# Moving the staging copy behind the copy-back and the store on ScalarE in the last stage of a four-layer graph network

## The chip, the cores and the metric

One core of one Trainium2 chip runs the whole kernel. The metric is device time in microseconds of that core, median of several runs. The core has TensorE (PE, with its weight loads PEld), VectorE (DVE), ScalarE (ACT), GpSimd (POOL) and SyncE (SP), and 16 DMA engines that they share.

## The reference, cut to what matters

Four graph layers follow each other on 6250 nodes of 128 features and 100000 edges, sorted by destination. The change is in the last one, the maximum over a node's incoming messages:

```python
x_src = x[src]
for r in range(num_edge_rels):
    hr = x_src @ weight[r] + bias[r]
    msg = jnp.where((rel == r)[:, None], hr, msg)
agg = jax.ops.segment_max(msg, dst, num_segments=num_nodes)
deg = jax.ops.segment_sum(jnp.ones_like(dst, jnp.float32), dst, num_segments=num_nodes)
agg = jnp.where((deg > 0)[:, None], agg, jnp.zeros((), x.dtype))
h = x @ weight[-1] + bias[-1] + agg
```

The destinations are drawn as `6250 * uniform ** 2`, so low nodes have many edges and high nodes few.

## The kernel before, in words

Ahead of the last stage, the products of all nodes with the four relation weights stand in `y_tab` in HBM. The last stage (the last block of the program, L2700 to L2913) gathers one row of `y_tab` for each edge. The sorted edges are cut into 112 groups of 896 (`GE`, 7 x 128), the nodes into 49 blocks of 128. The unit of work is a **step**: one pair of a group and a block that has edges in it. There are 160 steps (`SN`), 112 + 49 - 1. Groups of many-edged blocks make one step each; towards the end most groups reach over a block's border and make two.

What each engine does:

- POOL issues seven indirect DMAs a group into a ring of eight groups (`RG`), and for each group that has landed raises `group_landed`. A slot is free again once SP has seen the last step of its group staged (`group_freed`).
- ACT runs `body(i)`, L2896, for each step. First `window_values` reads three registers from a table. Then `stage_group(i + 2)` (L2875) waits until the group of step i + 2 has landed, and copies it from the ring into one of two buffers. `load_mask(i + 2)` (L2881) waits for the scan of step i and issues the DMA of the 128 x 896 mask. `keep_back(i)` (L2886) waits for the transposes back of step i and copies them out of PSUM. `store(i - 2)` (L2891) waits for the block's sum on DVE and for the store before it, and issues the DMA to `out`.
- PE runs in each body: `turn(i + 1)` (L2839), seven transposes of the staged edges; `select(i - 1)` (L2854), seven fp32 products that pick each node's last edge (they count as 14 instructions); `back(i)` (L2846), seven transposes of the scanned edges. `turn` needs the staging copy, `select` the copy of `keep_back`, `back` the scan.
- DVE runs in each body: `scan(i)` (L2782), a running maximum along the edges, which needs the transposed edges and the mask; `add(i - 2)` (L2804); the carry to the next step (L2786, L2788); `build(i)` (L2794), the selection matrix.

Each engine takes its instructions strictly in the order in which the program lists them, and that order is written out by hand; only semaphores tie the engines together. `walk_steps` (L686) calls the bodies: the first four and the last ones unrolled, those between in a hardware loop of two steps a turn.

Of the kernel before, what the change touches and what calls it, by code (L numbers as in the profile page):

```python
# [123 lines left out]
def build(nc, a, out):  # L124
    assert QL % 2 == 0 and NT % NG == 0 and GN % RG == 0
    groups = NT // NG
    with ExitStack() as ctx:
# [221 lines left out]
        def wait_apart(engine, sem, value):  # L349


            engine.wait_ge(sem, value)
            engine.sem_inc(passed, 1)  # L353
# [311 lines left out]
        def after(engine, c, n):  # L665

            if not (isinstance(n, int) and n <= 0):
                engine.wait_ge(c.sem, c.past(n))

        def inside(s):  # L670
            return not isinstance(s, int) or 0 <= s < SN

        def loaded_values(kind, at, bounds):

            why = "the walk tables are made on the chip from counts below these bounds"
            _, values = nc.values_load_multi_w_load_instructions(at, engines=(kind,), skip_runtime_bounds_check_because=why)
            return [nc.s_assert_within(value, low, high, skip_runtime_bounds_check_because=why)
                    for value, (low, high) in zip(values, bounds)]

        def window_values(kind, table, w, first, bounds):  # L680

            last = first + len(bounds)
            at = table[0:1, w, first:last] if isinstance(w, int) else table[0:1, bass.ds(w, 1), first:last].rearrange("o w k -> o (w k)")
            return loaded_values(kind, at, bounds)

        def walk_steps(engine, body):  # L686

            for i in range(-1, 4):
                body(i, i % 2)
            with engine.Fori(2, SN // 2 - 1) as pair:  # L690
                for b in range(2):
                    body(pair * 2 + b, b)
            for i in range(SN - 2, SN + 4):
                body(i, i % 2)
# [695 lines left out]
        with nc.Block() as block:  # L1390
# [58 lines left out]
            def _(dve):  # L1449
# [203 lines left out]
                def body(w):  # L1653
                    here, next_here = fine_here(w), fine_here(w + 1)
                    if next_here:
                        steps = window_step.of(dve, w + 1, 11)
                        tile, _, back = window_values(mybir.EngineType.DVE, walk_rows1, w + 1, 3 * QW, AHEAD1)
                    if here:
                        starts = window_values(mybir.EngineType.DVE, walk_rows1, w, 0, STEP1)
                    for q in range(fine_steps(w)):  # L1660
                        if here:
                            build(w * QW + q, q % 2)
                            weigh(w * QW + q, q % 2, starts[q], partial(mark, w + 1, tile) if next_here and q == QW - 1 else None)
                            if q == 0:
                                factor(w)
                        if next_here:
                            if q == 3:
                                run(w + 1, steps)
                            if q == 4:
                                link(w + 1, steps, tile, back)  # L1670
                            if q == 5:
                                top(w + 1, steps)
                            if q == 6:
                                score(w + 1, steps, tile)
                            if q == QW - 1 and not here:
                                mark(w + 1, tile)
                        if here:
                            if q == 0:
                                if not (isinstance(w, int) and w == 0):
                                    add(w - 1, QW - 1)  # L1680
                            else:
                                add(w, q - 1)
# [592 lines left out]
        with nc.Block() as block:  # L2275
# [31 lines left out]
            def _(dve):  # L2307
# [142 lines left out]
                def body(w):  # L2450
# [14 lines left out]
                    if next_here:  # L2465
                        tile, _, back = window_values(mybir.EngineType.DVE, walk_rows, w + 1, 4 * WT, AHEAD2)
                        run(w + 1, steps)
                        chain(w + 1, steps, tile, back)
# [228 lines left out]
        with nc.Block() as block:  # L2697
# [172 lines left out]
            @block.scalar  # L2870
            def _(act):
                def stage_group(s, b, start, need):
                    after(act, edge_turned, s - 1)
                    wait_apart(act, group_landed.sem, group_landed.past(need))
                    nc.scalar.copy(staged_t[b].rearrange("p (t d) -> p t d", d=D),  # L2875
                                   ring[:, bass.ds(start, GT * RW)].rearrange("p (t w) -> p t w", w=RW)[:, :, 0:D]
                                   ).then_inc(edge_staged.sem, 1)

                def load_mask(s, b, need):
                    after(act, edge_scanned, s - 1)  # L2880
                    act.dma_start(mask_t[b], cut_row[0:1, bass.ds((need - 1) * GE, GE)].broadcast_to([P, GE])).then_inc(mask_loaded[b].sem, 16)  # L2881

                def keep_back(s, b):
                    after(act, edge_back, s + 1)
                    after(act, block_summed, s - 1)
                    nc.scalar.copy(kept_t[b], back_ps).then_inc(edge_kept.sem, 1)  # L2886

                def store(s, j):
                    after(act, block_added, s)
                    after(act, block_stored, s * 16)  # L2890
                    act.dma_start(out[bass.ds(j * P, P), :], x[:, bass.ds(j, 1), :].rearrange("p j d -> p (j d)")  # L2891
                                  ).then_inc(block_stored.sem, 16)

                STEP = [(0, NT - 2), (0, (RG - 1) * GT * RW), (1, GN)]

                def body(i, b):  # L2896
                    if not isinstance(i, int) or 0 <= i < SN + 2:
                        j, start, need = window_values(mybir.EngineType.Activation, scalar_walk, i, 0, STEP)
                    if inside(i) and inside(i + 2):
                        stage_group(i + 2, b, start, need)  # L2900
                        load_mask(i + 2, b, need)
                    if inside(i):
                        keep_back(i, b)
                    if inside(i - 2):
                        store(i - 2, j)

                act.wait_ge(walk_laid.sem, walk_laid.past(1))
                for s in range(2):
                    start, need = loaded_values(mybir.EngineType.Activation, pe_walk[0:1, s, :], STEP[1:3])
                    load_mask(s, s, need)  # L2910
                    stage_group(s, s, start, need)
                walk_steps(act, body)
                act.wait_ge(block_stored.sem, block_stored.past(SN * 16))  # L2913

# [20 lines left out]
```

## Time and profile before

| | |
|---|---|
| median of 3 runs | 5781.57 us (5770.94 to 5782.72) |
| the profiled execution's own time | 5770.94 us |
| its span, from the first to the last instruction | 5769.2 us |
| mean granted TensorE clock | 0.784 |
| busy: PE, DVE, ACT, POOL | 62%, 56%, 34%, 67% |
| last stage | from about 4770 us to the end |

The span is what the rows below measure; 1.7 us of the time lie around it. Busy shares are averages over stages with different limits; what a change in the last stage is worth must be read there.

### The profile page before, as it was taken

How to read it: one execution, taken by the hardware profiler on the slowest of the kernel's cores; microseconds unless marked ns; L12 is line 12 of the kernel's file. 1: busy time of each engine (PE TensorE's matmuls, PEld its weight loads, DVE VectorE, ACT ScalarE, POOL GpSimd, SP SyncE). 2: the span in 40 equal slices, each digit the busy share in tenths (PEclk: the TensorE clock that was granted, in tenths of full speed). 3: DMA queues.
4: the chain of work that ended last, by engine and by line, in shares of the span. 5: the costliest groups of instructions: out<-in, count | busy, mean ns of one | idle time of the engine just before them, and what ended most of it. 6: DMA issues, size and time to landing. Idle time of an engine off the chain costs nothing. (4 is left out here: it accounts for less than half of the span.)

```text
span 5769.2 us, 98732 instructions
## 1 busy us (share of the span) xinstructions
PE 3557.6 (62%) x18635; PEld 3071.3 (53%) x18636; DVE 3229.4 (56%) x8215; ACT 1950.9 (34%) x6380; POOL 3863.7 (67%) x4036
## 2 busy tenths in 40 slices
PE   3444456544565543889999887234556575667677
PEld 3444455444455542677777745224445544656666
DVE  4233344434455655788888863434455664455677
ACT  2111111111122211566777654123334441222333
POOL 4777777677777757777777103777777707777776
PEclk9667778766667756999999997566667786788899
DMA  4222222211111112344443220222222223333333
GB/s 124 61 62 63 64 65 66 74 53 52 53 53 53 53 37 75 106 113 116 121 118 115 88 84 24 53 53 53 53 53 53 51 80 96 94 96 102 104 112 103
DMA packets 347571, 439.10 MB, mean 76 GB/s; under 512 B 129314, under 2 KB 243822, under 8 KB 347359
## 3 DMA queue, kind: packets, MB, share of 16 engines
q0 software_dynamic: 129056, 262.08, 17.4%
q1 hardware_dynamic: 148596, 117.11, 6.5%
q10 hardware_dynamic: 69819, 58.90, 3.5%
q14 instruction: 77, 0.63, 0.0%
q8 instruction: 23, 0.38, 0.0%
HBM read 324.58 MB, written 113.18 MB: 76 GB/s over the span
## 5 line engine op out<-in xcount | busy, mean ns | idle before, releaser
L1000 PE MATMUL pa<-arena,weighted 128*128 x4480 | 869.7, 370 | 848.7 <-POOLq L719 491.3
L1000 PEld LDWEIGHTS pa<-arena,weighted 128*128 128x128 f32 x4480 | 804.0, 275 | 902.7 <-issue 902.6
L2709 POOL DMA_INDIRECT arena<-y_tab,y_idx x784 | 740.5, 944 | 395.7 <-issue 220.3
L1405 POOL DMA_INDIRECT arena<-t_tab,src_idx x784 | 778.2, 993 | 265.7 <-issue 218.7
L725 POOL DMA_INDIRECT arena<-h_tab,src_idx x784 | 742.3, 947 | 306.0 <-issue 221.5
L2288 POOL DMA_INDIRECT arena<-t_tab,src_idx x784 | 754.2, 962 | 244.9 <-issue 220.3
L725 POOL DMA_INDIRECT arena<-sage_tab,src_idx x784 | 740.1, 944 | 260.9 <-issue 216.1
L2529 PE MATMUL pa<-weighted 128*128 128x130 f32 x2240 | 429.8, 369 | 18.2 <-ACT weighted L2607 8.0
L2529 PEld LDWEIGHTS pa<-weighted 128*128 128x128 f32 x2240 | 400.5, 276 | 30.9 <-issue 15.6
L870 DVE SCALAR_TENSOR_TENSOR scan_t<-scan_t,alpha,pa 128x130 f32<-128x130 f32 x320 | 110.3, 345 | 497.8 <-PE pb L1007 333.4
L2854 PE MATMUL pd<-arena,weighted 128*128 128x128 f32 x2240 | 355.5, 323 | 37.0 <-ACT arena L2886 29.5
L862 DVE TENSOR_TENSOR weighted<-pd,rel 128x896 f32<-128x896 f32 x320 | 348.1, 1088 | 51.2 <-issue 44.6
L430 POOL DMA_INDIRECT start_rows<-nodeval,start_idx x98 | 101.0, 1031 | 409.6 <-DVE nodeval L2203 337.3
L2854 PEld LDWEIGHTS pd<-arena,weighted 128*128 128x128 f32 x2240 | 334.5, 235 | 61.1 <-issue 46.4
L1045 ACT COPY out_rows<-pb 128x128 f32<-128x128 f32 x320 | 84.6, 264 | 830.2 <-PE pb L1007 715.4
L1761 PE MATMUL pa<-weighted 128*128 128x264 f32 x976 | 315.9, 406 | 57.6 <-ACT weighted L1834 38.2
L2875 ACT COPY arena<-arena 128x896 f32 x160 | 150.1, 938 | 586.8 <-POOLq L2703 497.8
L1834 ACT ACTIVATE weighted<-arena,weighted 128x128 f32 x976 | 317.5, 390 | 64.2 <-POOLq L1396 49.4
L1761 PE MATMUL pa<-arena,weighted 128*128 128x264 f32 x976 | 301.6, 391 | 50.7 <-DVE arena L1567 38.8
L2607 ACT ACTIVATE weighted<-arena,weighted 128x64 f32 x1280 | 323.0, 335 | 19.7
L1834 ACT ACTIVATE arena<-arena 128x128 f32 x976 | 307.9, 389 | 14.6
L1763 PE MATMUL pc<-weighted 128*128 128x256 f32 x976 | 296.5, 386 | 0.0
(553 smaller groups left out, 7187.2 us busy)
## 6 DMA issues: line engine op xcount, KB each, us to landing
gat_tab<-out_rows SPq DMA_DIRECT2D x244, 260.0 KB
mask<-cut_row ACTq DMA_DIRECT2D x160, 224.0 KB
arena<-t_tab,src_idx POOLq DMA_INDIRECT x1568
arena<-h_tab,src_idx POOLq DMA_INDIRECT x784
arena<-sage_tab,src_idx POOLq DMA_INDIRECT x784
y_tab<-arena SPq DMA_DIRECT2D x49, 256.0 KB, 2.3
arena<-y_tab,y_idx POOLq DMA_INDIRECT x784
arena<-gat_tab SPq DMA_DIRECT2D x12, 1040.0 KB, 5.0
```

The lines of the kernel that those rows point to most:

```text
L725: nc.gpsimd.indirect_dma_start(out=rows[:, g % RG * GT + t, 0:D], out_offset=None, in_=table[:, :], in_offset=bass.IndirectOffsetOnAxis(ap ...
L862: v.tensor_tensor(hot[b].rearrange("p (t n) -> p t n", n=P), node_row.unsqueeze(1).broadcast_to([P, GT, P]), at.unsqueeze(2).broadcast_to( ...
L1000: ins = nc.tensor.matmul(pa[:, b * CE:b * CE + RW], hot[b][:, t * P:(t + 1) * P], ring[:, bass.ds(start + t * RW, RW)], start=(t == 0), st ...
L1405: nc.gpsimd.indirect_dma_start(out=rows[:, g % QR * QT + t, :], out_offset=None, in_=t1_tab[:, :], in_offset=bass.IndirectOffsetOnAxis(ap= ...
L1761: nc.tensor.matmul(pa[:, b * CE:b * CE + HALF], one, flow1[b][:, t * YW:t * YW + HALF], start=(t == 0), stop=(t == QT - 1))
L1763: ins = nc.tensor.matmul(pc[:, b * CE:b * CE + 2 * D], one, flow1[b][:, t * YW + HALF:(t + 1) * YW], start=(t == 0), stop=(t == QT - 1))
L1834: ins = nc.scalar.activation(flow1[b][:, at:at + D], ring1[:, bass.ds(start + t * TW, D)], ACT.Copy, scale=flow1[b][:, t * YW + 2 * D + hd ...
L2288: nc.gpsimd.indirect_dma_start(out=rows[:, g % RB * GT + t, :], out_offset=None, in_=t2_tab[:, :], in_offset=bass.IndirectOffsetOnAxis(ap= ...
L2529: ins = nc.tensor.matmul(pa[:, b * CE:b * CE + BW], hot2[b][:, t * P:(t + 1) * P], flow[b][:, t * BW:(t + 1) * BW], start=(t == 0), stop=( ...
L2607: ins = nc.scalar.activation(flow[b][:, at:at + HD], ring2[:, bass.ds(start + t * BW + hd * HD, HD)], ACT.Copy, scale=flow[b][:, at + HD:a ...
L2709: nc.gpsimd.indirect_dma_start(out=edge_rows[:, g % RG * GT + t, 0:D], out_offset=None, in_=y_tab[:, :], in_offset=bass.IndirectOffsetOnAx ...
L2854: ins = nc.tensor.matmul(last_ps, hot[b][:, t * P:(t + 1) * P], kept_t[b][:, t * P:(t + 1) * P], start=(t == 0), stop=(t == GT - 1))
```

## The change

In `body` of ScalarE, the staging copy of step i + 2 moves from the front of the body to its end, behind `load_mask(i + 2)`, `keep_back(i)` and `store(i - 2)`. Nothing is added or removed, and the two steps ahead of the loop stay as they are.

```diff
                     if not isinstance(i, int) or 0 <= i < SN + 2:
                         j, start, need = window_values(mybir.EngineType.Activation, scalar_walk, i, 0, STEP)
                     if inside(i) and inside(i + 2):
-                        stage_group(i + 2, b, start, need)
                         load_mask(i + 2, b, need)
                     if inside(i):
                         keep_back(i, b)
                     if inside(i - 2):
                         store(i - 2, j)
+                    if inside(i) and inside(i + 2):
+                        stage_group(i + 2, b, start, need)
```

## Rows read from the trace of the kernel before

**Rows 1.** Chain of work that ended last, by line, from the page.
```profile
POOL arena L2709 10%; DMA arena<-y_tab,y_idx 3%; PE pd L2854 0%; ACT arena L2886 0%; PE pb L2839 0%; PE pc L2846 0%; POOLq L2703 0%; ACT arena L2875 0%; POOL weighted L2716 0%; DVE x L2804 0%; DVEq L2804 0%; ACTq L2875 0%; ACTq L353 0%; POOLq L423 0%
```

**Rows 2.** Waits of the last stage: waiter, releaser, us in total, times, longest.
```profile
ACT arena L2875 <- POOLq L2703: 497.8, 96, 14.3
DVE weighted L2782 <- DMA mask<-cut_row: 322.9, 107, 5.2
```

**Rows 3.** Chain that ended last, 5740 us to the end: start, us, what.
```profile
5739.77 2.46 DMA arena<-y_tab,y_idx
...
5748.51 4.63 DMA arena<-y_tab,y_idx
...
5753.38 0.95 ACT arena L2875
...
5754.37 1.75 PE pb L2839 x7
5756.12 2.39 PE pd L2854 x14
```

**Rows 4.** Timeline of ACT, 5742 us to 5754 us: start, us, [idle before].
```profile
5742.46 0.94 ACT L2875 COPY arena<-arena 128x896 f32 x1 [3.14 <-POOLq L2703]
...
5745.25 0.94 ACT L2875 COPY arena<-arena 128x896 f32 x1 [1.04 <-PE pb L2839]
...
5747.14 0.91 ACT L2886 COPY arena<-pc 128x896 f32<-128x896 f32 x1 [0.95 <-PE pc L2846]
5747.47 0.37 ACTq L2891 DMA_DIRECT2D out<-x  x1
```

**Rows 5.** Timeline of PE, 5742 us to 5749 us.
```profile
5743.46 0.98 PE L2839 MATMUL pb<-ident,arena 128*128 128x128 f32 x7 [1.26 <-ACT arena L2875]
5744.44 1.82 PE L2854 MATMUL pd<-arena,weighted 128*128 128x128 f32 x14
5746.10 0.93 PE L2846 MATMUL pc<-ident,weighted 128*128 128x128 f32 x7
```

**Rows 6.** Timeline of ACT, 4816 us to 4824 us: copy-back and staging copy in succession.
```profile
4821.03 0.91 ACT L2886 COPY arena<-pc 128x896 f32<-128x896 f32 x1 [2.38 <-PE pc L2846]
4822.01 0.94 ACT L2875 COPY arena<-arena 128x896 f32 x1
```

**Rows 7.** Staging copies (L2875) by stretch: ACT busy (x copies), granted clock, DMA.
```profile
4920.90:5753.30 832.40, 134.20 (x143) 0.86 0.37 103
...
5060.80:5375.40 314.60, 46.92 (x50) 0.84 0.36 99
5375.40:5753.30 377.90, 69.47 (x74) 0.91 0.40 110
...
5663.70:5753.30 89.60, 17.83 (x19) 0.95 0.44 114
```

**Rows 8.** Timeline of ACT: four staging copies that open a group.
```profile
4920.98 0.94 ACT L2875 COPY arena<-arena 128x896 f32 x1 [6.98 <-POOLq L2703]
...
5060.84 0.94 ACT L2875 COPY arena<-arena 128x896 f32 x1 [6.99 <-POOLq L2703]
...
5375.45 0.94 ACT L2875 COPY arena<-arena 128x896 f32 x1 [6.96 <-POOLq L2703]
...
5663.79 0.94 ACT L2875 COPY arena<-arena 128x896 f32 x1 [6.91 <-POOLq L2703]
```

**Rows 9.** Timeline of PE: a step after a pause of 1.18 us, one after 2.49.
```profile
5577.44 0.98 PE L2839 MATMUL pb<-ident,arena 128*128 128x128 f32 x7 [1.18 <-ACT arena L2875]
...
4834.58 0.98 PE L2839 MATMUL pa<-ident,arena 128*128 128x128 f32 x7 [2.49 <-ACT arena L2875]
4835.57 2.82 PE L2854 MATMUL pd<-arena,weighted 128*128 128x128 f32 x14
4838.19 1.60 PE L2846 MATMUL pc<-ident,weighted 128*128 128x128 f32 x7
```

**Rows 10.** Timeline of PE in the second walk, products (L1000) after a pause.
```profile
1375.22 3.37 PE L1000 MATMUL pa<-arena,weighted 128*128 x14 [2.40 <-DVE weighted L862]
...
1912.74 1.83 PE L1000 MATMUL pa<-arena,weighted 128*128 x14 [2.21 <-DVE weighted L862]
...
2039.63 2.49 PE L1000 MATMUL pa<-arena,weighted 128*128 x14 [2.39 <-DVE weighted L862]
```

**Rows 11.** Timeline of ACT, 5538 us to 5546 us: copy-back, store, next staging copy.
```profile
5543.63 0.91 ACT L2886 COPY arena<-pc 128x896 f32<-128x896 f32 x1 [0.79 <-PE pc L2846]
5543.96 0.37 ACTq L2891 DMA_DIRECT2D out<-x  x1
5545.59 0.94 ACT L2875 COPY arena<-arena 128x896 f32 x1 [1.06 <-DMA out<-x]
```

**Rows 12.** Timeline of DVE, 5755 us to 5759 us: the last scan.
```profile
5756.71 2.08 DVE L2782 TENSOR_TENSOR_SCAN weighted<-mask,alpha,pb 128x896 f32<-128x896 bf16 x1 [3.46 <-DMA mask<-cut_row]
```

## The prediction

> **What bounds the kernel now.** I read the chain of work that ended last first. In the last stage it is the gathers and their landings and nothing else until the very end: POOL's issue has 10% of the whole span, its DMA 3%, every other line 0% [rows 1]. So the stage is paced by POOL. The chain in order of time gives the pace: the last gathers of two successive groups start at 5739.77 and 5748.51, 8.74 us apart [rows 3], seven gathers a group. Next the waits: ACT's staging copy waits 497.8 us for landings, and the scan waits 322.9 us for the mask [rows 2], whose DMA is issued only behind that staging copy. Both waits are slack of a stage that POOL paces. Last I read the end: the last landing releases a staging copy at 5753.38 [rows 3], and the span ends 15.8 us later, at 5769.2.
>
> The question is therefore not how long ACT waits but whether the walk in its new order still keeps up with 8.74 us a group.
>
> **The change, part by part.** It adds no instruction. It moves three things.
>
> The mask is issued ahead of the wait for the landing, so it lands early. That removes the scan's mask waits, which lie beside POOL's gathers. What is left is the last step: its scan starts at 5756.71 after a wait for the mask [rows 12], while its transposes end at 5756.12 [rows 3]. That is 0.6 us, and the chain there passes through PE's `select`, not through the scan. I take nothing. The Trainium skill (DMA: Bandwidth & Descriptors, Rules for kernel authors) says to issue a DMA early and wait on it late. The scan's waits agree with it as far as they go, and by it alone the sum would be 5770 us.
>
> `keep_back` and `store` no longer queue behind a landing. PE's order puts `select(i)` behind `turn(i + 2)` all the same, so in the tail nothing starts earlier. I take nothing here too.
>
> The staging copy now queues behind `keep_back(i)`, and this is the cost. Follow what is queued behind what. Staging of step k + 2 releases `turn(k + 2)`. PE then runs `select(k)` and `back(k + 1)`. Only then can ACT run `keep_back(k + 1)`, and only behind it the staging of step k + 3. Before, staging of k + 3 did not wait for this: at 5742.46 and 5745.25 two staging copies follow each other in 2.79 us [rows 4]. Now the steps form one serial ring through PE and ACT, and two steps of one group can no longer be close together.
>
> The length of the ring, from a step at full clock: staging copy to `turn`, 5742.46 to 5743.46, 1.00 us [rows 4, 5]. `turn`, `select`, `back`, 5743.46 to 5747.03, 3.57 us [rows 5]. End of `back` to the copy-back, 5747.14, 0.11 us [rows 4, 5]. Copy-back to a staging copy queued right behind it, 4821.03 to 4822.01, 0.98 us [rows 6]. The store's issue between them takes 0.37 us and starts 0.33 us into the copy [rows 4], so it hides under the copy's 0.91. Sum 5.66 us, of which PE pauses 1.00 + 0.11 + 0.98 = 2.09 us and works 3.57.
>
> PE now pauses 2.09 us in every step, and what its clock does is the open price. Lower bound: eight steps of the stage begin after pauses of 1.18 to 1.42 us at full clock (the first of them in [rows 9]); all stay at 2.4 GHz and their work takes 3.57 us on average. Upper bound: ten steps begin after pauses of 2.49 to 2.92 us, and in all ten part of the work is at 1.2 GHz. In the one with the shortest pause `select` takes 2.82 us and `back` 1.60 [rows 9]; the ten take 4.97 us on average. So a step costs between 5.66 and 2.09 + 4.97 = 7.06 us. The pause of 2.09 us is nearer to 2.49 than to 1.42. The nearest rows with such a pause are the products of the second walk (1300 to 2200 us): after full clock and a pause of 1.9 to 2.5 us, 22 groups of products follow, and 19 are slower than the 1.83 us of full clock (first, one of the three at full clock, and last in [rows 10]). I take this share: 5.66 + 19/22 x 1.40 = 6.87 us a step.
>
> The Trainium skill (TensorE: Matmul & The Clock Gate, Part 4) says that transposes don't count as work for the clock. Here seven of them take 0.98 us at one time and 1.75 at another [rows 3, 9], so they follow both levels, and the measurement decides. I give them no price of their own.
>
> **The sum.** Where groups have one step, 6.87 us fit into 8.74 and nothing is lost. A group of two steps needs 13.74. The walk falls behind for good where the steps still to come, at 6.87 us each, take longer than POOL's gathers; the start that gives the latest end counts. That is the staging copy at 5060.84 [rows 8], after which 124 more follow (50 + 74 in two stretches without the first, plus the last at 5753.38) [rows 7]. The last staging copy then starts at 5060.84 + 124 x 6.87 = 5912.7 instead of 5753.38, and with the tail of 15.8 us the span is 5928.5. The span grows by 159.3, so the profiled execution's 5770.94 becomes 5930 us. The ring of eight groups holds 8 x 8.74 = 70 us of lag, so POOL will have to wait for free slots, at no further cost, since seven full groups lie ahead of the walk. The median of the runs shown is 10.6 us above the profiled execution; the sum is made against the latter, and the range takes in the difference.
>
> **The rivals.**
>
> - The clock holds through the 2.09 us pauses. For it: the eight pauses up to 1.42 us, and three of the 22 products. Against it: the other 19. The step is then 5.66 us, the decisive start the staging copy at 5375.45 with 74 behind it [rows 7, 8]: 5375.45 + 74 x 5.66 = 5794.3, plus 15.8 and the 1.7 us around the span, 5812 us. The Trainium skill (TensorE: Matmul & The Clock Gate, Why this matters for your kernels) warns only of pauses longer than this one; by that rule this rival is the outcome.
> - The pause is longer. Before, a staging copy behind a store starts 1.96 us after the copy-back [rows 11], with register reads and the loop's branch between. If part of this is the store's and stays, the pause is 1.00 + 0.11 + 1.96 = 3.07, the step 3.07 + 4.97 = 8.04 us, the start 4920.98 with 143 behind it [rows 7, 8], and the time 4920.98 + 143 x 8.04 + 15.8 + 1.7 = 6088 us. Against it: the register reads stay at the front of the body, beside PE's work.
> - Not slower: the walk still keeps up and POOL hides the new order. The place is the last part, with the most steps: from 5663.79 to 5753.38, 19 steps, 4.72 us each [rows 7, 8]. If a step costs less than 4.72, nothing is lost and the time is 5770 to 5782 us, at best 0.6 us of mask better. It needs the ring to be 0.94 us shorter than the rows give at full clock; the only overlap unaccounted for, a copy that starts before the other ends, is about 0.1 us. That the early mask moves the end by more than 0.2% I see no mechanism for.
>
> **How the numbers follow.** The forecast, a step of 6.3 to 7.06 us, time 5865 to 5965 (all steps at 7.06 give 5060.84 + 124 x 7.06 + 17.5 = 5954, and the median may be 10.6 above): 0.52. The clock holds, or mostly, 5800 to 5865: 0.30. Longer pause, above 5965: 0.07. Not slower: 0.11, of which 0.03 I leave for faster by a way not seen. I give 5930. The range 5800 to 5965 holds the first two cases, 0.82. About 0.2% (12 us) is what a measurement of this kernel can tell from no change; beyond it slower has 0.89, within it 0.08, faster 0.03.
>
> **What would show it.** In the changed kernel the staging copies never follow each other in under 5.6 us, and the scan hardly waits for the mask any more. From about 5060 us on the staging copy no longer waits for POOL; its releaser is the work on PE and the copy-back. Towards the end PE shows regular pauses of about 2.1 us, with a granted clock around 0.8 where it was 0.91 to 0.95 [rows 7] (the clock-holds rival: 0.95 or above). POOL waits for free slots late in the stage, and its last gather no longer ends the chain. The prediction is wrong if two staging copies of one group still stand 2.8 us apart, or if the mean step of the last part is 4.72 us as before; its size is wrong if the mean step is not 6.87.

## The result and the profile after

The changed kernel takes 5934.99 us (median of 4 runs, 5929.08 to 5937.46), the kernel before 5781.77 us (4 runs). The ratio is 1.0268, 95% interval 1.025 to 1.0286: slower by 2.7%. The profiled execution took 5929.27 us with a span of 5927.5 us. The forecast was 5930 us for the profiled execution, with a span of 5928.5.

The chain that ended last has changed hands. This is its list by line, from the page of the changed kernel, to be read against [rows 1], where POOL's gathers and their DMA had 13% and every other line 0%:

```profile
PE 9%; POOL 4%; issue 2%; ACT 2%; ACTq 1%; DMA 1%; DVE 0%; POOLq 0%; DVEq 0%
PE pd L2854 5%; POOL arena L2709 4%; PE pc L2846 2%; ACT arena L2875 2%; PE pa L2839 1%; PE pb L2839 1%; ACTq L2891 1%; DMA arena<-y_tab,y_idx 1%; ACT arena L2886 0%; ACTq L668 0%; ACTq L2875 0%; ACTq L352 0%; ACTq L353 0%; POOL weighted L2716 0%; ACTq L676 0%
```

The waits of its last stage (waiter, releaser, us in total, times, longest), against [rows 2]:

```profile
ACT arena L2886 <- PE pc L2846: 797.8, 156, 28.4
...
POOL arena L2709 <- SPq L2731: 79.8, 19, 5.6
ACT arena L2875 <- POOLq L2703: 39.5, 12, 14.7
```

ACT's waits for landings fell from 497.8 us to 39.5, and in their place the copy-back waits 797.8 us for PE, 156 times. The scan's wait for the mask is gone from the list. POOL now waits for free ring slots, 79.8 us. A wait of 458 us disappeared and the kernel became slower. The first wait was slack and the second is the ring; the experiments below test both.

ACT's timeline of the changed kernel at 5801 to 5811 us shows the ring, against [rows 4]:

```profile
5802.93 0.94 ACT L2875 COPY arena<-arena 128x896 f32 x1
5804.22 0.34 ACTq L2881 DMA_DIRECT2D mask<-cut_row  x1
5808.98 0.91 ACT L2886 COPY arena<-pc 128x896 f32<-128x896 f32 x1 [5.11 <-PE pc L2846]
5809.31 0.37 ACTq L2891 DMA_DIRECT2D out<-x  x1
5809.96 0.94 ACT L2875 COPY arena<-arena 128x896 f32 x1
```

And PE between these two staging copies and in the next step, against [rows 5]; each step opens with a pause of 2.0 to 2.1 us, and part of its work is at 1.2 GHz:

```profile
5803.93 1.19 PE L2839 MATMUL pb<-ident,arena 128*128 128x128 f32 x7 [2.02 <-ACT arena L2875]
5804.91 3.19 PE L2854 MATMUL pd<-arena,weighted 128*128 128x128 f32 x14
5807.90 0.97 PE L2846 MATMUL pc<-ident,weighted 128*128 128x128 f32 x7
5810.95 1.38 PE L2839 MATMUL pa<-ident,arena 128*128 128x128 f32 x7 [2.08 <-ACT arena L2875]
```

Staging copy to turn is 1.00 us, PE's work 4.94 (5803.93 to 5808.87), 0.11 to the copy-back, 0.98 to the next staging copy: 7.03 us. Some steps keep full clock, as this one (PE, 5899 to 5905 us):

```profile
5900.27 0.98 PE L2839 MATMUL pb<-ident,arena 128*128 128x128 f32 x7 [2.02 <-ACT arena L2875]
5901.09 1.73 PE L2854 MATMUL pd<-arena,weighted 128*128 128x128 f32 x14
5902.66 0.93 PE L2846 MATMUL pc<-ident,weighted 128*128 128x128 f32 x7
```

The staging copies of the late part, counted by stretch as in [rows 7] (ACT busy, x copies, granted clock, DMA share, GB/s):

```profile
5063.90:5911.60 847.70, 116.23 (x124) 0.78 0.31 86
```

The one that corresponds to 5060.84 before starts at 5063.97, the last at 5911.65, 124 steps later: 6.84 us a step. Of these 124 distances 14 are near 5.4 us, 108 near 7.0, two longer. The granted clock is 0.78 where it was 0.84 and 0.91.

### The profile page after: what moved, and what is told of

Same layout as the page of the kernel before. It is cut to its first block and busy times, and to the rows that moved or that the text cites. A ratio compares the mean times of both kernels' runs of the same rounds, so it can differ in the third digit from the quotient of the medians.

```text
span 5927.5 us, 98732 instructions
## 1 busy us (share of the span) xinstructions
PE 3654.2 (62%) x18635; PEld 3174.2 (54%) x18636; DVE 3238.8 (55%) x8215; ACT 1958.6 (33%) x6380; POOL 3864.0 (65%) x4036
## 5 line engine op out<-in xcount | busy, mean ns | idle before, releaser
L1000 PE MATMUL pa<-arena,weighted 128*128 x4480 | 863.8, 368 | 853.1 <-POOLq L719 497.7
L1000 PEld LDWEIGHTS pa<-arena,weighted 128*128 128x128 f32 x4480 | 798.7, 274 | 906.6 <-issue 906.3
L2854 PE MATMUL pd<-arena,weighted 128*128 128x128 f32 x2240 | 445.5, 381 | 2.0 <-ACT arena L2886 2.0
L2854 PEld LDWEIGHTS pd<-arena,weighted 128*128 128x128 f32 x2240 | 432.1, 295 | 2.5 <-ACT arena L2886 2.5
L2886 ACT COPY arena<-pc 128x896 f32<-128x896 f32 x160 | 145.0, 906 | 813.3 <-PE pc L2846 797.8
```

What stands on the lines that cost most here:

```text
L1000: ins = nc.tensor.matmul(pa[:, b * CE:b * CE + RW], hot[b][:, t * P:(t + 1) * P], ring[:, bass.ds(start + t * RW, RW)], start=(t == 0), st ...
L2854: ins = nc.tensor.matmul(last_ps, hot[b][:, t * P:(t + 1) * P], kept_t[b][:, t * P:(t + 1) * P], start=(t == 0), stop=(t == GT - 1))
```

## The experiments

The kernels of the experiments carry one more register operation (an AND with 255) ahead of each wait for a landed group, on PE and on ACT, which the changed kernel as measured above does not have. The first two runs say what it costs. Only the line of the last stage is shown.

**The kernel before, with that operation.**

```diff
-                    wait_apart(act, group_landed.sem, group_landed.past(need))
+                    wait_apart(act, group_landed.sem, group_landed.past(need & 255))
```

> The kernel before, unchanged but for one register operation (an AND with 255) ahead of each wait for a landed group, on PE and ACT. All kernels of this study carry it, and this run says what it costs. It stands beside waits that are slack, so I expect the time of before: 5770 to 5785 us, ratio 0.998 to 1.002. A rival: it lengthens ScalarE's path in each step; then over 0.2% slower.

5775.62 us against 5773.66 of before in the same runs, ratio 1.0001 (0.9992 to 1.001). It costs no time that can be measured in this kernel.

**The changed kernel, with that operation.** The same line, in the changed kernel.

> The changed kernel with the register operation that all kernels of this study carry: 5925 to 5945 us, as without it, since the operation comes while ScalarE waits for its own copy. Rival: it lies on the ring and costs 0.05 us a step, 6 us or more.

5931.5 us against 5777.25, ratio 1.0264 (1.0247 to 1.0281), as without it. The mean step is 6.84 us again (5070.44 to 5918.56 in 124 steps). Yet the operation does lie on the ring, as the rival said: the staging copy starts 0.98 to 1.04 us behind the copy-back, where it was 0.91 to 0.98 without the operation, and PE's pause is 2.09 or 2.15 us, where it was 2.02 or 2.08:

```profile
5807.88 0.91 ACT L2886 COPY arena<-pc 128x896 f32<-128x896 f32 x1 [5.12 <-PE pc L2846]
5808.86 0.94 ACT L2875 COPY arena<-arena 128x896 f32 x1
```

These 0.06 us a step show in the fast steps (5.4 to 5.5 us instead of 5.3 to 5.4) and not in the time. The other kernels must be read against this one.

**PE's back ahead of its select.** ScalarE's changed order stays.

```diff
                     if inside(i + 1):
                         turn(i + 1, 1 - b)
-                    if inside(i - 1):
-                        select(i - 1, 1 - b)
                     if inside(i):
                         back(i, b)
+                    if inside(i - 1):
+                        select(i - 1, 1 - b)
```

> The changed order on ScalarE, and on PE back(i) ahead of select(i-1). Theory of the ring: select leaves the ring, which is then stage to turn 1.00, turn 0.98, back 0.93, 0.11 and copy-back to stage 0.98, about 4.0 us at full clock, below the 4.72 us a step that POOL allows; select fills the pause, so the clock holds. The whole loss goes: 5765 to 5785 us, and two staging copies of one group stand about 4 us apart. Rival, the cost is ScalarE's own order (the copy-back and the store ahead of the staging copy, whatever PE does): 5925 to 5945 us.

5775.19 us against 5773.66, ratio 1.0 (0.9991 to 1.0009). The whole loss is gone, with ScalarE's changed order in place. So the order on ScalarE costs nothing by itself; the loss needs the ring that it closes through PE with `select` inside it. PE and ACT of this kernel, from 5743 us on:

```profile
5744.47 0.99 PE L2839 MATMUL pa<-ident,arena 128*128 128x128 f32 x7 [0.59 <-ACT arena L2875]
5745.29 0.93 PE L2846 MATMUL pc<-ident,weighted 128*128 128x128 f32 x7
5746.05 1.73 PE L2854 MATMUL pd<-arena,weighted 128*128 128x128 f32 x14
```

```profile
5743.48 0.94 ACT L2875 COPY arena<-arena 128x896 f32 x1
5744.53 0.34 ACTq L2881 DMA_DIRECT2D mask<-cut_row  x1
5746.33 0.91 ACT L2886 COPY arena<-pc 128x896 f32<-128x896 f32 x1 [1.92 <-PE pc L2846]
5746.60 0.37 ACTq L2891 DMA_DIRECT2D out<-x  x1
5747.38 0.94 ACT L2875 COPY arena<-arena 128x896 f32 x1
```

The ring is now 3.90 us (5743.48 to 5747.38; 4.0 was forecast), and PE's pause is 0.59 us, since `select` fills it. The granted clock of its last part is 0.95, as before the change [rows 7]:

```profile
5650.00:5753.00 103.00, 74.97 (x600) 70.98 (x599) 78.64 (x110) 39.66 (x43) 77.86 (x83) 0.95 0.44 114
```

This edit shortens the ring and fills the pause at once, so it does not say how much of the loss is the clock. The next ones do.

**Filling the pause.** The changed kernel with seven transposes of the identity added, into a buffer that the next `turn` overwrites. They are of no use to the result.

```diff
                     if inside(i):
                         back(i, b)
+                        for _ in range(7):
+                            nc.tensor.transpose(turned_ps[b][:, 0:P], ident[:, :], ident[:, :])
```

> The changed kernel, and on PE seven more transposes of the identity behind back(i), into a PSUM buffer that the next turn overwrites. They do no useful work and take 0.9 us of the 2.1 us pause. Theory that the clock makes the larger part of the loss: the granted clock goes to 0.95 or above in the last part, a step takes 5.39 to 5.66 us, and the time falls to 5790 to 5820 us though PE does more. Rival, the loss is the ring at any clock, or more work on PE can only cost: 5930 us or more.

5795.51 us against 5773.66, ratio 1.004 (1.0025 to 1.0056). More work on PE took the loss from 154 us, as in the control, to 21.9 us. The added work was transposes only, and with it the granted clock of the last part rose from 0.78 in the control to 1.00. This is the row of the last part, with PE, PEld, DVE, ACT and POOL busy, then the granted clock:

```profile
5650.00:5753.00 103.00, 77.23 (x666) 72.72 (x665) 69.74 (x95) 35.02 (x38) 74.75 (x80) 1.00 0.41 105
```

The last 19 steps take 5.43 us each. At that step the arithmetic of the prediction has its latest end from this staging copy of the kernel before, with 55 behind it:

```profile
5480.29 0.94 ACT L2875 COPY arena<-arena 128x896 f32 x1 [6.69 <-POOLq L2703]
```

5480.29 + 55 x 5.43 = 5778.9, 26 us behind 5753.38. In the trace of this run the last staging copy starts at 5778.48.

**Three, and one.** The same edit with `range(3)` and `range(1)`.

> As the run with seven filling transposes, with three: the pause is about 1.6 us instead of 2.0. Theory that the clock is lost to the pause, and that there is an edge between 1.3 and 2.0 us: if 1.6 us holds, granted clock 0.95 or above and 5790 to 5815 us; if it does not, 0.8 and 5920 us or more. The rows of before held at 1.42 us, so I expect it to hold. Rival, that the gain of the seven came from their number (more work, whatever the pause): a part of the gain in proportion, 3 of 7, about 5875 us.

> As before with one filling transpose: a pause of about 1.9 us. The run with the store last had a pause of 1.91 us and lost the clock; by that 5905 to 5935 us. Rival in proportion, 1 of 7: about 5915 us, so this run can't tell the two apart in time; the granted clock of single stretches can (both levels by turns, or full throughout).

Three: 5797.13 us against 5777.25, ratio 1.0038 (1.0024 to 1.0052). One: 5929.25 us, ratio 1.0264 (1.0247 to 1.0281). The gain is not in proportion to the number: three bring all of it, one brings nothing. The pauses were longer than I had put them (1.6 and 1.9 us). Here are two steps with three transposes, and the granted clock of the same kernel's last part:

```profile
5705.69 0.98 PE L2839 MATMUL pb<-ident,arena 128*128 128x128 f32 x7 [1.76 <-ACT arena L2877]
...
5711.15 0.98 PE L2839 MATMUL pa<-ident,arena 128*128 128x128 f32 x7 [1.82 <-ACT arena L2877]
```

```profile
5650.00:5753.00 103.00, 69.13 (x589) 64.63 (x589) 69.92 (x97) 34.87 (x39) 75.62 (x81) 1.00 0.43 106
```

With one transpose:

```profile
5700.88 1.61 PE L2839 MATMUL pa<-ident,arena 128*128 128x128 f32 x7 [2.04 <-ACT arena L2877]
5702.30 2.77 PE L2854 MATMUL pd<-arena,weighted 128*128 128x128 f32 x14
...
5707.92 0.98 PE L2839 MATMUL pb<-ident,arena 128*128 128x128 f32 x7 [1.98 <-ACT arena L2877]
```

```profile
5650.00:5753.00 103.00, 72.88 (x440) 69.33 (x440) 55.79 (x75) 27.63 (x30) 56.57 (x60) 0.78 0.32 82
```

So with pauses of 1.76 and 1.82 us PE keeps 2.4 GHz throughout this part, and with pauses of 1.98 and 2.04 it loses it in most steps. Each added transpose shortens the pause and lengthens the work by about 0.1 us, so the two runs do not say which of the two counts.

**The store last.** The changed kernel with the store behind the staging copy.

```diff
                     if inside(i):
                         keep_back(i, b)
-                    if inside(i - 2):
-                        store(i - 2, j)
                     if inside(i) and inside(i + 2):
                         stage_group(i + 2, b, start, need)
+                    if inside(i - 2):
+                        store(i - 2, j)
```

> The changed kernel with the store behind the staging copy: mask, copy-back, staging copy, store. Theory of the ring: the store's issue hides under the copy-back, so nothing changes, 5925 to 5945 us. Rival, the staging copy is late because of the store's waits and its issue: the step gets shorter by 0.4 us or more and the time falls below 5890 us.

5914.03 us against 5773.66, ratio 1.0243 (1.0227 to 1.0258). Neither expectation was met: it is below the one and far above the other. The trace shows the staging copy 0.80 us behind the copy-back, where the changed kernel with the same register operation has 0.98 to 1.04, and a pause of 1.91 us, where that kernel has 2.09 or 2.15:

```profile
5701.94 0.91 ACT L2886 COPY arena<-pc 128x896 f32<-128x896 f32 x1 [5.11 <-PE pc L2846]
5702.59 0.37 ACTq L2891 DMA_DIRECT2D out<-x  x1
5702.74 0.94 ACT L2875 COPY arena<-arena 128x896 f32 x1
5703.73 0.75 PEld L2839 LDWEIGHTS pa<-ident,arena 128*128 128x128 f32 x7 [2.15 <-ACT arena L2875]
5703.73 1.07 PE L2839 MATMUL pa<-ident,arena 128*128 128x128 f32 x7 [1.91 <-ACT arena L2875]
```

So the store ahead of the staging copy does cost the ring about 0.2 us. The mean of the last 77 steps is 6.69 us, and 69 of them are still at about 6.8. The clock is lost at 1.91 us too.

**Only the mask early.** Mask, staging copy, copy-back, store.

```diff
                     if inside(i) and inside(i + 2):
-                        stage_group(i + 2, b, start, need)
                         load_mask(i + 2, b, need)
+                        stage_group(i + 2, b, start, need)
                     if inside(i):
                         keep_back(i, b)
```

> Only the mask's load ahead of the staging copy; the staging copy stays ahead of the copy-back: mask, staging copy, copy-back, store. Theory of the ring: no ring through the copy-back, so the time of before, 5765 to 5785 us, within 0.2%, and the scan's waits for the mask (322.9 us before) go to under 60 us without a gain. Rivals: the early load is what costs (towards 5935 us); the early load gains more than 0.2% (below 5765 us).

5782.32 us against 5783.27, ratio 1.0001 (0.9992 to 1.001). The scan's waits for the mask fell from 322.9 us to 14.0:

```profile
DVE weighted L2782 <- DMA mask<-cut_row: 14.0, 30, 0.7
```

No time came of it. The waits were slack.

**Half of the steps.** The changed order in steps 0 to 79 only, and from step 80 on only (`late` chooses the place of the staging copy). The first is shown, cut at the dots; in the second, True and False change places.

```diff
-                def body(i, b):
+                def body(i, b, late):
...
+                        if not late:
+                            stage_group(i + 2, b, start, need)
...
-                    if inside(i) and inside(i + 2):
+                    if inside(i) and inside(i + 2) and late:
                         stage_group(i + 2, b, start, need)
...
-                walk_steps(act, body)
+                for i in range(-1, 4):
+                    body(i, i % 2, True)
+                for lo, hi, late in ((2, 40, True), (40, SN // 2 - 1, False)):
+                    with act.Fori(lo, hi) as pair:
+                        for b in range(2):
+                            body(pair * 2 + b, b, late)
+                for i in range(SN - 2, SN + 4):
+                    body(i, i % 2, False)
```

> The changed order in steps 0 to 79 only, the old order from step 80 on. Theory of the ring: the walk is some 30 us late at step 80 and makes it up again, since in the old order a step needs only 3.7 us where POOL allows 4.72 or more: the time of before, 5765 to 5785 us. Rival, each step in the new order costs a fixed amount: half of the loss, about 5855 us.

> The old order in steps 0 to 79, the changed order from step 80 on. Theory of the ring: the last staging copy starts at 5357.98 + 77 x 6.84 = 5884.7 instead of 5753.4, so 131 us of the 155 remain: 5900 to 5915 us. Rival, a fixed amount for each step: half of the loss, about 5855 us.

Early half: 5783.85 us against 5783.27, ratio 1.0 (0.9991 to 1.0009). Late half: 5912.12 us, ratio 1.0222 (1.0206 to 1.0238), 129 us more than before where 131 were expected. A fixed cost per step is refuted. In the early half's run the staging copy of step 82 starts at 5387.13, against 5367.11 in the run with the mask early from the same chip; the last one starts at 5764.03 against 5763.77. The walk was 20 us late, where some 30 had been expected, and had made them up by the end. In the late half's run the last 77 steps take (5895.25 - 5368.5) / 77 = 6.84 us each.

## Why the prediction was right, and where its terms were off

- **POOL paces the stage, and ACT's 497.8 us of waiting are slack.** Right. In the changed kernel they all but vanished and the time rose; with `back` ahead of `select` the time is that of before under ACT's changed order.
- **The early mask brings nothing.** Right, tested by itself.
- **The staging copy closes a ring through `turn`, `select`, `back` and the copy-back.** Right: taking `select` out of the ring gives back the whole loss.
- **The ring at full clock, 5.66 us.** Too long: the first two staging copies of the decisive stretch stand 5.39 us apart (5063.97 and 5069.36). PE's work took 3.32 us (5900.27 to 5903.59) instead of 3.57. The select opens 0.82 us behind the turn, where it was 0.98 in [rows 5]; what it waits for is hardly ever late any more (it waited for the copy-back 65 times before, twice now). With 5.39 us, the clock-holds rival would have been 5480.29 + 55 x 5.39 + 17.5 = 5794 us and not 5812; the runs with three and seven transposes are that rival, at 5797 and 5796.
- **The pause of 2.09 us loses the clock in most steps.** Right. Slow steps took 7.0 us where the bound was 7.06, and 14 of 124 stayed fast where I had 3 of 22 (14 of 124 is 11%, 3 of 22 is 14%). The mean was 6.84 instead of 6.87: the slow and the fast steps were both shorter than I thought, and the fast ones fewer. The share came from another loop with other work between its pauses, and that it fits so well is partly luck. So is the nearness of the total: the decisive start came 3.1 us later than in the sum, and the 124 steps together took 4.2 us less.
- **The rule that warns only of longer pauses** (the Trainium skill, TensorE: Matmul & The Clock Gate, Why this matters for your kernels). It would have given the clock-holds rival. Here repeated pauses of 1.91 to 2.15 us lose the clock in most steps, so the measurement decides against it.
- **The decisive stretch, 124 steps from 5060.84.** Right; the copy starts at 5063.97, of which 2.5 us are a stage that began later. The tail is 15.9 us (5911.65 to 5927.5), 15.8 forecast. That the late half costs 129 of the 154 us agrees with it.
- **What would show it.** POOL does wait for slots, and the clock is 0.78. One sign was wrong: staging copies do follow each other in less than 5.6 us, in the 14 fast steps.
- **The store hides under the copy-back.** Wrong by about 0.2 us a step: with the store last, the staging copy follows the copy-back in 0.80 us instead of 0.98 to 1.04, and the loss is 140 us instead of 154.
- **The longer-pause rival, 6088 us.** Its start was not the latest one: at 8.04 us a step, the staging copy at 4812.97, with 157 behind it, ends 5 us later. The pause it needed, 3.07 us, did not come.

The loss thus has two parts, from the runs of one chip: 19.9 us (5797.13 - 5777.25) for the ring at full clock, and 134 us (5931.5 - 5797.13) for the clock that is lost with its pause.

## What to carry to other kernels

Here the longest wait in the list was slack, because a slower engine paced the stage. Before removing such a wait, follow what the moved instruction now queues behind, and add up the ring that this closes, with the pause it leaves on TensorE. Compare that step to what the pacing engine allows where steps are densest, not on the average. Where TensorE is left with a regular pause, look at the granted clock of the stretch: here work in the pause, even useless transposes, gave back 134 us, where the ring at full clock cost 20. A useful piece of work, `select`, moved there by a swap of two lines, took away both.

## What the runs showed that I had not expected

- The edge is sharp. In the last part of one loop, pauses up to 1.82 us left the granted clock at 1.00 (5797 us) and pauses of 1.98 to 2.04 us brought it to 0.78 (5929 us): a difference of 132 us from two transposes of the identity. The length of the pause alone does not settle it: after 2.02 or 2.08 us, 14 of 124 steps of the changed kernel still ran at full clock.
- The mean step was 6.84 us in four kernels whose pauses and start differ: the changed one, its control (6.84), the one with one filling transpose (6.84) and the one with the new order in the late half (6.84). With the store last it was 6.69. In the changed kernel the granted clock falls 110 times and rises 109 times from 5063 to 5915 us, about once for each slow step; why the mean comes out the same is left open here.
- No kernel of the experiments beat the one before; the gathers' pace of 8.74 us a group was in none of them touched.
